# A decoder layer whose one-of-eight expert stage runs on tokens sorted by expert, through an indirect scatter to DRAM

## What was changed

The expert stage is taken out of the pipeline except for the gate. The two gate matrices are multiplied into one (wR), so the logits of an item are one product. In step s the item r=s-5 gets its one-hot row, and its place in its expert's bucket by two products (a triangular matrix by the one-hot rows, and ones by the count seen so far); the exponential is now ScalarE's. GpSimd then scatters the item's 128 rows of 130 words (features, score, token number) with an indirect DMA into 8 buckets of 1,024 rows in DRAM. The buckets are filled beforehand with empty rows, whose token number is out of bounds. When all items are scattered, 15 tiles of 128 rows are computed: the first 128 rows of each of the 8 buckets with that expert's weights (static tiles), and 7 general tiles for what a bucket holds beyond 128 rows, found by a short plan on VectorE and TensorE, fetched by indirect gathers, with the weights addressed by a register. Each tile has its LayerNorm and is scattered to the output by token number; rows out of bounds are skipped. The 8 masked copies, their transposes, both products over all experts, and the 8 multiply-adds per item are gone, and so is the per-item store.

```diff
--- before.py
+++ after.py
+OVER = ITEMS - 1
+TILES = E + OVER
+SLOTS = E * OVER
+ROW = C + 2
+CAP = ITEMS * P
+FAR = 1000000
...
+    e_of, m_of = np.repeat(np.arange(E), OVER), np.tile(np.arange(1, OVER + 1), E)
+    slot = np.zeros((SLOTS, 3 + OVER + SLOTS), np.float32)
+    slot[:, 0] = CAP * e_of + P * m_of
+    slot[:, 1] = (F + C + C) * e_of
+    slot[:, 3:3 + OVER] = np.arange(1, OVER + 1)
+    slot[:, 3 + OVER:] = np.arange(SLOTS)[:, None] <= np.arange(SLOTS)[None, :]
+    tri = (np.arange(P)[:, None] < np.arange(P)[None, :]).astype(np.float32)
+    base = np.tile(np.arange(E, dtype=np.float32) * (CAP // P), (P, 1))
+    fill = np.zeros((P, ROW), np.float32)
+    fill[:, C + 1] = np.full(P, FAR, np.int32).view(np.float32)
+    ids = (np.arange(ITEMS)[None, :] * P + np.arange(P)[:, None]).astype(np.int32)
...
+    bkt = nc.dram_tensor("bkt", [E * CAP, ROW], FP32, kind="Internal").ap()
...
+            def fill(e):
+                if e == 0:
+                    sp.wait_ge(sem("empty_in"), 16)
+                sp.dma_start(bkt[bass.ds(e * CAP, CAP), :].rearrange("(p r) c -> p r c", p=P), xt[:, 0:E, :]).then_inc(sem("filled"), 16)
+            for s in range(4, ITEMS):
+                phase_a(s, s % 2)
+                fill(2 * (s - 4))
+                fill(2 * (s - 4) + 1)
...
+            sp.wait_ge(sem("bkt_in"), 16 * ITEMS)
+            for t in range(0, E, 2):
+                sp.dma_start(xt[:, t, :], bkt[bass.ds(t * CAP, P), :]).then_inc(sem(f"xt_in{t}"), 16)
+            sp.wait_ge(sem("out_stored"), 16 * TILES)
...
+            def scatter(r):
+                if r == 0:
+                    pool.wait_ge(sem("filled"), 16 * E)
+                    pool.wait_ge(sem("ids_done"), 1)
+                need(pool, "x2_done", r)
+                need(pool, "score_done", r)
+                need(pool, "pos_done", r)
+                pool.indirect_dma_start(bkt, bass.IndirectOffsetOnAxis(pos[:, r:r + 1], 0), x2[:, r, :], None,
+                                        bounds_check=E * CAP - 1, oob_is_err=False).then_inc(sem("bkt_in"), 16)
             def phase_bc(s, par):
...
+                r = s - 5
+                if live(r):
+                    scatter(r)
                 phase_b(s, par)
...
+            turnover(phase_a, phase_b)
+            pool.wait_ge(sem("wgm_done"), 1)
+            pool.tensor_tensor(wg_r[:, :], wg_m[:, :], nhalf[:, 0:1].to_broadcast([P, E]), ALU.pow).then_inc(sem("wgr_done"), 1)
+            for s in range(4, ITEMS + 5):
                 phase_bc(s, s % 2)
+            def gather(j):
+                pool.indirect_dma_start(xt[:, E + j, :], None, bkt, bass.IndirectOffsetOnAxis(src_row[:, j:j + 1], 0),
+                                        bounds_check=E * CAP - 1, oob_is_err=False).then_inc(sem(f"xt_in{E + j}"), 16)
+            def tile_out(t):
+                par = t % 2
+                pool.wait_ge(sem("ln3_dve"), 3 * t + 3)
+                pool.tensor_tensor(rs3[:, par:par + 1], ve3[:, par:par + 1], nhalf[:, :], ALU.pow).then_inc(sem("ln3_rstd"), 1)
+            def tile_store(t):
+                pool.wait_ge(sem("yo_done"), t + 1)
+                pool.indirect_dma_start(out_d, bass.IndirectOffsetOnAxis(xt[:, t, C + 1:C + 2].bitcast(mybir.dt.int32), 0), yo[:, t, :], None,
+                                        bounds_check=ITEMS * P - 1, oob_is_err=False).then_inc(sem("out_stored"), 16)
+            pool.wait_ge(sem("bkt_in"), 16 * ITEMS)
+            pool.wait_ge(sem("plan"), 8)
+            for t in range(TILES + 1):
+                if t == 0:
+                    gather(0)
+                    gather(1)
+                if 2 <= t + 1 < OVER:
+                    gather(t + 1)
+                if t < TILES:
+                    tile_out(t)
+                if t > 0:
+                    tile_store(t - 1)
...
+                if live(r):
+                    need(pe, "x2T_ev", r)
+                    need(pe, "pos_done", r - 1)
+                    pe.matmul(ps[:, 7, 0:E], x2T[:, :], wR[:, :], start=True, stop=True).then_inc(sem("logit_done"), 1)
...
+                    need(pe, "oh_done", r)
+                    pe.matmul(ps[:, 7, P:P + E], tri[:, :], oh[:, 1 - par, :], start=True, stop=False)
+                    need(pe, "seen_done", r)
+                    pe.matmul(ps[:, 7, P:P + E], onesb[:, :], seen[:, 1 - par, :], start=False, stop=True).then_inc(sem("rank_done"), 1)
...
                 if live(f):
                     need(pe, "x2_done", f)
...
+            pe.matmul(ps[:, 7, 0:E], wg_in[:, 0:C], wg_in[:, C:C + E], start=True, stop=True)
+            pe.matmul(ps[:, 7, E:2 * E], ones16[:, :], wg_sq[:, :], start=True, stop=True).then_inc(sem("wR_mm"), 1)
+            for s in range(4, ITEMS + 5):
+                if s == 5:
+                    pe.wait_ge(sem("wR_done"), 1)
                 phase_bc(s, s % 2)
+            pe.wait_ge(sem("plan"), 1)
+            pe.matmul(ps[0:SLOTS, 5, 0:1], spread[:, :], onesb[:, 0:1],
+                      start=True, stop=True).then_inc(sem("count_done"), 1)
+            pe.wait_ge(sem("plan"), 2)
+            pe.matmul(ps[0:SLOTS, 4, 0:1], slot[:, 3 + OVER:], full[:, :], start=True, stop=True).then_inc(sem("order_done"), 1)
+            pe.wait_ge(sem("plan"), 5)
+            pe.matmul(ps[:, 5, P:P + 3 * OVER], ones56[:, :], sel3[:, :, :].rearrange("p a j -> p (a j)"),
+                      start=True, stop=True).then_inc(sem("table_done"), 1)
+            def x_tr(t):
+                par = t % 2
+                pe.wait_ge(sem(f"xt_in{t}"), 16)
+                if t > 1:
+                    pe.wait_ge(sem("xtT_ev"), t - 1)
+                pe.transpose(ps[:, par, 0:P], xt[:, t, 0:C], ident[:, :]).then_inc(sem("xt_tr"), 1)
+            def hidden(t, col=None):
+                par = t % 2
+                pe.wait_ge(sem("xtT_ev"), t + 1)
+                if t > 1:
+                    pe.wait_ge(sem("gt_done"), t - 1)
+                if t < E:
+                    for k in range(2):
+                        mm = pe.matmul(ps[:, 2 + par, k * P:(k + 1) * P], w12[:, t * 512 + k * P:t * 512 + (k + 1) * P], xtT[:, par, :],
+                                       start=True, stop=True)
+                else:
+                    pe.matmul(ps[:, 2 + par, 0:F], xtT[:, par, :], w12[:, bass.ds(col, F)], start=True, stop=False)
+                    mm = pe.matmul(ps[:, 2 + par, 0:F], ones[:, :], bf[:, bass.ds(bcol[t - E], F)], start=False, stop=True)
+                mm.then_inc(sem("h_done"), 1)
+            def g_tr(t):
+                par = t % 2
+                pe.wait_ge(sem("gt_done"), t + 1)
+                if t > E + 1:
+                    pe.wait_ge(sem("gtT_ev"), t - 1 - E)
+                for k in range(2):
+                    mm = pe.transpose(ps[:, 6 + par, k * P:(k + 1) * P], gt[:, par, k * P:(k + 1) * P], ident[:, :])
+                mm.then_inc(sem("gt_tr"), 1)
+            def second(t):
+                par = t % 2
+                if t > 1:
+                    pe.wait_ge(sem("y3_done"), t - 1)
+                if t < E:
+                    pe.wait_ge(sem("gt_done"), t + 1)
+                    for k in range(2):
+                        pe.matmul(ps[:, 4 + par, 0:C], gt[:, par, k * P:(k + 1) * P], w12[:, t * 512 + F + k * C:t * 512 + F + (k + 1) * C],
+                                  start=(k == 0), stop=False)
+                    mm = pe.matmul(ps[:, 4 + par, 0:C], ones[:, :], bf[:, t * (F + C) + F:(t + 1) * (F + C)], start=False, stop=True)
+                else:
+                    pe.wait_ge(sem("gtT_ev"), t + 1 - E)
+                    for k in range(2):
+                        pe.matmul(ps[:, 4 + par, 0:C], gtT[:, par, k * P:(k + 1) * P], w12[:, bass.ds(wreg[t - E] + F + k * C, C)],
+                                  start=(k == 0), stop=False)
+                    mm = pe.matmul(ps[:, 4 + par, 0:C], ones[:, :], bf[:, bass.ds(bcol[t - E] + F, C)], start=False, stop=True)
+                mm.then_inc(sem("o_done"), 1)
+            wreg, bcol = [], []
+            x_tr(0)
+            for t in range(TILES + 2):
+                if t + 1 < TILES:
+                    x_tr(t + 1)
+                if t == E - 1:
+                    for j in range(OVER):
+                        wreg.append(pe.value_load(wcol[0:1, j:j + 1], min_val=0, max_val=(E - 1) * 512))
+                        bcol.append(pe.value_load(wcol[0:1, OVER + j:OVER + j + 1], min_val=0, max_val=(E - 1) * (F + C)))
+                if t < TILES:
+                    hidden(t, wreg[t - E] if t >= E else None)
+                if t > E and t - 1 < TILES:
+                    g_tr(t - 1)
+                if t == 1:
+                    pe.wait_ge(sem("wcol_done"), 2)
+                if 0 < t <= E:
+                    second(t - 1)
+                if t - 2 >= E:
+                    second(t - 2)
...
+                    need(act, "gate", r, 2, 4)
+                    need(act, "score_done", r - 1)
```

(168 more changed lines are left out.)

228 lines of the change are left out of this document (50 added, 178 removed).

## What the kernel has to compute

```python
# x: 16 x 64 x 128; experts E=8, C=128, H=256, G=16; 1,024 tokens in all
x = layernorm(x + self_attention(x))               # 16 heads of 64, ALiBi, causal
x = layernorm(x + cross_attention(x, ctx, mask))   # 16 heads of 8
# feed-forward: each token goes to one expert
x_red = x @ w_red
wg_n = wg / jnp.maximum(jnp.linalg.norm(wg, axis=1, keepdims=True), 0.0001)
logits = x_red @ wg_n.T
gates = jax.nn.softmax(logits, axis=1)
scores, idx = jnp.max(gates, axis=1), jnp.argmax(gates, axis=1)
h = gelu(x @ W1[idx] + b1[idx])                    # per token, exact gelu
o = (h @ W2[idx] + b2[idx]) * scores[:, None]
x = layernorm(x + o)
```

## Where the time went without the edit

| | |
|---|---|
| time, median of 3 runs | 294.61 us (293.76 to 296.88) |
| the profiled execution: own time / span | 298.52 us / 296.7 us |
| busy, PE | 266.9 us, 90% |
| busy, VectorE (DVE) | 191.7 us, 65% |
| busy, ScalarE (ACT) | 121.3 us, 41% |
| busy, GpSimd (POOL) | 93.4 us, 31% |
| chain that ended last | PE 60%, DVE 13%, issue 10%, POOL 7%, ACT 5%, DMA 3% |

### Its profile

The page is one execution under the profiler, slowest core; times in us unless marked ns, Lnnn a source line. Parts: engine busy times, 40 slices in busy tenths (PEclk is TensorE's granted clock), DMA queues, the critical chain, the costliest instruction groups (busy, mean ns, idle before and its releaser), DMA issues.

```text
span 296.7 us, 5298 instructions
## 1 busy us (share of the span) xinstructions
PE 266.9 (90%) x1917; PEld 191.4 (64%) x1917; DVE 191.7 (65%) x518; ACT 121.3 (41%) x248; POOL 93.4 (31%) x103
## 2 busy tenths in 40 slices
PE   6795999999999999998892888999999999889991
PEld 6473458384757657556781877868788767566670
DVE  1294456485858476675665777587778865858725
ACT  2101052435344545459643548473845422312200
POOL 6000230303031220305664286464627140422200
PEclk9776699999999999999756579998897999999998
DMA  7904130011010101924531675304203010100000
GB/s 241 354 11 153 19 126 2 3 44 55 11 56 11 55 11 55 122 67 60 120 23 43 95 122 74 30 2 64 27 10 26 2 27 13 17 9 3 9 9 9
DMA packets 68479, 16.25 MB, mean 55 GB/s; under 512 B 61107, under 2 KB 66592, under 8 KB 68198
## 3 DMA queue, kind: packets, MB, share of 16 engines
q1 hardware_dynamic: 67700, 14.85, 24.4%
q10 hardware_dynamic: 754, 1.07, 1.0%
HBM read 11.10 MB, written 4.82 MB: 54 GB/s over the span
## 4 chain that ended last, share of the span: by engine, by line
PE 60%; DVE 13%; issue 10%; POOL 7%; ACT 5%; DMA 3%; ACTq 1%; SPq 0%; POOLq 0%; DVEq 0%
PE ps L724 9%; PE ps L510 7%; PE ps L694 7%; PE ps L562 4%; PE ps L548 4%; POOL nA L420 3%; PE ps L685 3%; PE ps L648 3%; PE ps L538 3%; PE ps L521 2%; POOL nB L451 2%; PE ps L668 2%; DVE sA L930 2%; DMA wk<-in_wk 2%; PE ps L726 2%
## 5 line engine op out<-in xcount | busy, mean ns | idle before, releaser
L420 POOL TENSOR_TENSOR nA<-eA,iA 128x1024 f32<-128x1024 f32 x8 | 15.5, 1933 | 83.4 <-DVE iA L933 75.5
L724 PE MATMUL ps<-spare,w 128*128 128x128 f32 x256 | 32.6, 281 | 1.9 <-ACT spare L842 1.7
L724 PEld LDWEIGHTS ps<-spare,w 128*128 128x128 f32 x256 | 29.8, 191 | 5.2 <-issue 4.7
L521 PE MATMUL ps<-mT,xTa 128*64 128x512 f32 x128 | 29.2, 597 | 0.2 <-DVE zs L926 0.2
L412 POOL TENSOR_TENSOR rs<-ve,nhalf 128x1 f32<-128x1 f32 x24 | 13.5, 562 | 50.4 <-DVE ve L912 50.4
L771 ACT ACTIVATE Zs<-ps 128x512 f32<-128x512 f32 x32 | 18.8, 598 | 25.2 <-PE ps L521 25.2
L694 PE MATMUL ps<-w,gl 128*128 128x512 f32 x64 | 29.0, 596 | 0.0
L510 PE MATMUL ps<-xTa,gT 128*128 128x128 f32 x224 | 26.4, 276 | 0.3 <-ACT wgT L809 0.3
L510 PEld LDWEIGHTS ps<-xTa,gT 128*128 128x128 f32 x224 | 25.6, 192 | 0.5 <-ACT wgT L809 0.4
L438 POOL TENSOR_TENSOR pA<-sB,mB 128x512 f32<-128x512 f32 x16 | 16.7, 1044 | 19.1 <-DVE mB L1008 19.1
L950 DVE TENSOR_REDUCE mA<-ps 128x16 f32<-128x1024 f32 x8 | 9.8, 1225 | 19.0 <-PE ps L548 16.0
(11 more groups left out here) (156 smaller groups left out, 482.2 us busy)
## 6 DMA issues: line engine op xcount, KB each, us to landing
qk_scr<-qk SPq DMA_DIRECT2D x8, 384.0 KB, 2.5
qk<-qk_scr SPq DMA_DIRECT2D x16, 192.0 KB, 4.2
w<-in_w SPq DMA_DIRECT2D x2, 1024.0 KB
wq<-in_wq SPq DMA_DIRECT2D x2, 258.0 KB, 3.7
wk<-in_wk ACTq DMA_DIRECT2D x2, 256.0 KB, 4.9
xTa<-in_xT SPq DMA_DIRECT2D x2, 256.0 KB, 5.9
wv<-in_wv SPq DMA_DIRECT2D x1, 512.0 KB, 5.9
wo<-in_wo ACTq DMA_DIRECT2D x1, 512.0 KB, 7.8
```

Of the source, the lines that this page charges most:

```text
L420: pool.tensor_tensor(nA[:, par, :].rearrange("p (h k) -> p h k", k=SEQ), eA[:, :, :], over(iA[:, :], SEQ), ALU.mult).then_inc(sem("nA_done ...
L521: mm = pe.matmul(ps[w * SEQ:(w + 1) * SEQ, k, :], xTa[:, j, b * SEQ:(b + 1) * SEQ], mT[:, w, n * 4:(n + 1) * 4, :], start=True, stop=True)
L724: pe.matmul(hid, w1[:, e, k * P:(k + 1) * P], xmT[:, e, :], start=(e == 0), stop=False)
```

## Timing with the edit

The edit cost 12.0% of the run time.

The changed kernel takes 331.68 us (331.08 to 332.08, 4 runs) against 295.75 us before (293.76 to 300.57, 4 runs): the ratio is 1.1201, with a 95% interval of 1.1146 to 1.1257. The ratio is worked out from the fast runs alone, so it isn't quite the quotient of the two medians. The kernel is 12% slower, and outside the predicted range of 275 to 305 us.

What follows compares the result with a forecast made beforehand. TensorE was taken to bound the old steps and GpSimd the new tail: steps to 222 us, drain and last item to 246, first variance 255, tiles 286, span 290.5, scaled to 289 us, range 275 to 305.

Steps and rivals of the forecast that it cites:

- serial tail: After the steps: a serial tail of 44 us, nearly paying back a gain of 16 in the steps and more in the drain.
- The pace of the tail: In the 15 expert tiles: GpSimd sets the pace, 15 x 0.57 + 20 x 1.1 = 30.6 us, to 286.
- a low clock in a sparse tail: TensorE falls to a low clock in the tail, general tiles follow; end near 304 us; slower side overall 0.36.
- Middle steps: Steps 5 to 8: 11.5 us a step, against 64.5 us together before; with the gate matrix they end at 222.
- the gate matrix: Making the combined gate matrix: 2 us, counted with the steps that end at 222.
- Drain steps: Steps 9 to 11: a bare chain of 7 us each, to 243.
- First tile: Start of the expert tiles: the first tile takes 3.5 us to its variance, reached at 255.
- The last item's chain: After step 11: the last item's gate and rank take 3 us more, to 246.
- the landing of the scatter and the loads: Before the first tile: the last scatter is issued and lands in 3 us, the static loads in 2.5.
- the end: After the last tile: the last store and the end add 4.5 us, to a span of 290.5.

## Afterwards

### Why the prediction was wrong

The main cause of the 12% is the serial tail. Once the last item is scattered nothing overlaps, and what follows took 65.0 us from the first expert tile to the end; at that moment the kernel before had 31.7 us left. Of the 65.0 us, 40.8 belong to the seven general tiles: with only the eight static tiles computed, the tail was 24.2 us and the kernel was level with the one before (ratio 0.9948, interval 0.9892 to 1.0004).

The prediction's outline was borne out: TensorE was the bound before, the steps lost that bound, and a gain there would be paid back by a serial tail. Its sum put the end of the span at 290.5 us; it came at 330.3, and the 39.8 us lie in these terms.

1. **The pace of the tail, 25.5 us: the step that failed.** I took GpSimd as the pace of all 15 tiles: a power of 0.57 us and an indirect store of 1.1 us for each, with 5 gathers, 30.6 us in all. Measured from the first tile's variance (271.4) to the last store's issue (327.5) it was 56.1 us. The prices were right: 0.59 us for the power, 1.05 us for the indirect store. What the sum left out on GpSimd is small: 0.2 to 0.4 us pass before each indirect transfer, so that with the eight static tiles alone a tile took it 1.8 us and not 1.67. But GpSimd was the pace only for the first tiles; then TensorE was, which the sum left out altogether, though its work could be counted from the diff. Two things made it so:
   - Fourteen register loads stood on TensorE's queue in front of the last static tile's products, and it did nothing for 7.8 us. I had not seen them as a cost at all. From the start of the first to the start of the last (276.6 to 285.4) one came every 0.68 us, of which the load itself is 0.30 and the rest is the arithmetic on the register and what lies between. The Trainium skill ("DMA: Bandwidth & Descriptors", Latency and other measured facts) gives about 600 ns as the floor of a `tensor_load`; this trace is near that only for a load with its arithmetic. With the weights read at fixed columns and no loads, the tail was 12.0 us shorter: the stop was gone, and the first two general tiles ran at the higher clock.
   - A general tile kept TensorE busy for 4.60 us at a granted clock of 0.50, the lower of its two levels (1.2 GHz). With 56 transposes put between the loads, so that TensorE wasn't idle, the clock stayed at 1.00 and the last static and the seven general tiles' products took 20.3 instead of 36.9 us; the time fell from 331.7 to 319.8. I had named a low clock in a sparse tail as a way to the slower side, with an end near 304 us. So the risk was seen, but it stood outside the sum, its price was set far too low, and the reason was another: the clock stayed low while TensorE's records show no idle time.
2. **Middle steps, 6.9 us.** I took 11.5 us a step, an allowance of 2 us on the 9.51 us of a step without expert work; steps 5 to 8 took 52.9 us, 13.2 each. The scatter stands first in GpSimd's step, so the score subtraction and the norm of other items wait for VectorE to find this item's place, 0.9 us pass before the scatter starts, and it takes 1.06 us. With the scatter moved to the end of GpSimd's step, the middle steps took 10.3 us and the kernel 312.7 us, 19.0 less. The start of step 5 came 2.0 us later than the 2 us I allowed for the gate matrix.
3. **Drain steps, 5.2 us.** I took 7 us each as a bare chain, for which no row stood; they took 26.2 us for three. The same loop binds them: with the scatter at the end of GpSimd's step they took 18.8.
4. **First tile, 2.6 us, and small terms.** From its first transpose to its variance it took 6.1 us instead of the 3.5 that I had assumed, at the low clock (0.55). The last item's chain was 0.6 us over; the landing of the scatter and the loads took 4.6 instead of 5.5, and the end 2.8 instead of 4.5.

The terms add to 25.5 + 2.0 + 6.9 + 5.2 + 2.6 + 0.6 - 0.9 - 1.7 = 40.2, which is 39.8 within the rounding.

The saving itself was real but small on the path. Steps 5 to 8 went from 64.5 to 52.9 us, 11.6 us, where TensorE's busy time in step 8 went from 16.79 to 8.84: the pipeline had other chains as long as four fifths of the step.

What stays open is why the granted clock fell when it did. An idle stop is not needed: with fixed columns and no stop it fell some 4 us into the general tiles. When the general tiles' two bias products, which use one row of the array (1.87 of 4.60 us), were swapped for products of the same output over all 128 rows, the clock rose to 1.00 within the tiles and the kernel took 318.3 us, 13.4 less. Part of that is not the clock's: at the same clock of 1.00 a general tile took 1.87 us with the swap and 2.54 without it. And with the transposes between the loads, the one-row products did not bring the clock down for 20 us. So these products are shown to matter here, and not shown to be enough; the swap also closed gaps in the loading of weights, and whether those or the rows count is not shown.

### What to carry to other kernels

Work that is taken out of a full pipeline and done after it must be priced as a serial stage with every engine's share in it, TensorE's queue included: fewer operations are worth nothing where they used to be hidden and now stand alone. Count instructions that the busy columns don't show, such as register loads on the queue of the engine that bounds the stage, and place them where that engine waits anyway. In an in-order queue, put an operation that waits for a late result of one item behind the work of the other items, not in front of it.

### What the runs showed of the hardware

- TensorE ran for 36.9 us (286.1 to 323.0) with no idle time in its records and stayed at a granted clock of 0.50, the lower of its two levels (1.2 GHz). The Trainium skill ("TensorE: Matmul & The Clock Gate", Part 1) says that "the default state is throttled, and activity releases the throttle"; the rise at 270 us, in the static tiles, agrees, and the general tiles show that being busy by the records is not sufficient.
- A product over one row is not cheaper than one over 128, and here it was dearer. At 0.50 the 256-column bias product took 1.15 us from start to start (306.42 to 307.57), and the 128-row product of the same width before it 0.99 (305.43 to 306.42). At 1.00 the bias product took 0.63 us, and a 128-row product put in its place 0.43: the one-row operand's load started with its product, the 128-row operand's 0.22 us ahead of it. The same page (Why this matters for your kernels) says that a product over 32 rows takes the time of one over 128; the trace agrees that fewer rows save nothing.
- The indirect transfers of 128 rows took GpSimd 0.99 to 1.20 us each to issue in the changed kernel, scatter, gather and store alike, and the stores followed each other at the pace of a power and a store, 1.8 to 1.9 us a tile, wherever TensorE was ahead and no gather stood between (3.2 us with one).
- The static tiles raised the clock to 1.00 after some 5 us in the changed kernel (at 270 us), and in the version with fixed columns and 128-row bias products, whose instructions up to there are the same, not at all in 25 us. The runs don't show what made the difference.
